# Routing from un-normalised rows and filling expert regions in DRAM group by group

## What was changed

The place of a token no longer depends on the counts of all tokens. In DRAM each expert has a region of 2048 rows, and a token goes to the next free row of its expert's region (`dest`), which is known as soon as its own group is routed (`carried`, `so_far`, `ranks`, `place`). Each tile is scattered there by an indirect DMA of GpSimd (`scatter`), 16 in all, four each for the four groups; a row now also holds its token number. Slots are read back by plain DMAs of SyncE at an address that it loads from `slot_at`, and rows beyond an expert's count are masked by `valid`. All regions, 8 x 2.1 MB, are filled with zeros first, by eight DMAs that ScalarE issues in the first attention group. The one-hot matmuls, the copy of rows in token order and the gathers go.

Routing transposes `x2` itself, multiplies by router weights from which each column's mean is taken (`rw_mid`), and multiplies the products by rstd. The head scales are no longer a power on GpSimd, but exp(-0.5 ln v) on ScalarE and one Newton step on GpSimd. The loops over pairs and slots are written out. Blank lines are left out of the diff.

```diff
-AHEAD = RING - 2
+ROWS_HELD = 7
...
-ROW = 2 * D
+ROW = 2 * D + 1
+REGION = TOK
...
+    sorted_rows = nc.dram_tensor("sorted_rows", (E * REGION, ROW), F32, kind="Internal").ap()
...
-            with sp.Fori(0, PAIRS) as p:
-                sp.wait_ge(rows_copied, p + 1)
-                sp.dma_start(normed_rows.rearrange("(t p) c -> p t c", p=P)[:, bass.ds(2 * p, 2)],
-                             srow[:, bass.ds(2 * p, 2)]).then_inc(rows_out, 16)
+            sp.wait_ge(slot_at_ready, 1)
+            sp.wait_ge(rows_out, 16 * TILES)
+            for i in range(SLOTS):
+                s = i % ROWS_HELD
+                at = sp.value_load(slot_at[0:1, i:i + 1], min_val=0, max_val=E * REGION - P)
+                reach(sp, y_ready, i - ROWS_HELD + 1)
+                sp.dma_start(frow[:, s], sorted_rows[bass.ds(at, P), :]).then_inc(frow_in[s], 16)
...
+            def scatter(g, tiles):
+                pool.wait_ge(numbers_set, 1)
+                pool.wait_ge(zeros_out, 16 * E)
+                pool.wait_ge(dest_ready, g + 1)
+                if g < GROUPS - 1:
+                    pool.wait_ge(x2_ready, 2 * g + 2)
+                else:
+                    pool.wait_ge(x2_late, 1)
+                    pool.wait_ge(x2_ready, PAIRS - 1)
+                for t in tiles:
+                    t += g * G
+                    pool.indirect_dma_start(sorted_rows, bass.IndirectOffsetOnAxis(ap=dest[:, t:t + 1], axis=0),
+                                            srow[:, t], None, bounds_check=E * REGION - 1,
+                                            oob_is_err=False).then_inc(rows_out, 16)
+            def newton(p, pp):
+                r, t = h_guess[:, pp], h_term[:, pp]
+                pool.wait_ge(h_guess_ready, p + 1)
+                nc.gpsimd.tensor_tensor(t, r, r, ALU.mult).then_inc(newton_step, 1)
+                pool.wait_ge(newton_step, 3 * p + 1)
+                nc.gpsimd.tensor_tensor(t, t, h_var[:, pp], ALU.mult).then_inc(newton_step, 1)
+                pool.wait_ge(newton_step, 3 * p + 2)
+                nc.gpsimd.tensor_scalar(t, t, -0.5, 1.5, ALU.mult, ALU.add).then_inc(newton_step, 1)
+                pool.wait_ge(newton_step, 3 * p + 3)
+                nc.gpsimd.tensor_tensor(h_scale[:, pp], t, r, ALU.mult).then_inc(h_scale_ready, 1)
             def pair(p, pp, last=False):
+                if there(p - 2):
+                    newton(p - 2, pp)
+                if p == PAIRS - 2:
+                    scatter(0, (0, 1))
+                if p == PAIRS - 1:
+                    scatter(0, (2, 3))
                 if there(p - 2):
                     add_heads(p - 2, pp, p - 1, p - 1)
-                if there(p - 1) and not last:
-                    pool.wait_ge(h_var_ready, p)
-                    root(h_scale[:, 1 - pp], h_var[:, 1 - pp], PH).then_inc(h_scale_ready, 1)
...
-                    root(z_rstd[:, pp], z_var[:, pp], 2).then_inc(z_rstd_ready, 1)
+                    root(z_rstd[:, p - 2], z_var[:, pp], 2).then_inc(z_rstd_ready, 1)
...
             pair(PAIRS - 1, 1, last=True)
+            scatter(1, (0, 1))
             add_heads(PAIRS - 1, 1, PAIRS, PAIRS - 1)
-            def gather(i, s):
-                pool.wait_ge(tile_token_set, i + 1)
...
-                pool.indirect_dma_start(frow[:, s], None, normed_rows, bass.IndirectOffsetOnAxis(ap=tile_token[:, s:s + 1], axis=0),
-                                        bounds_check=TOK - 1, oob_is_err=False).then_inc(frow_in[s], 16)
+            scatter(1, (2, 3))
+            for g in range(2, GROUPS):
+                scatter(g, range(G))
...
             def store(i, s):
                 pool.wait_ge(y_ready, i + 1)
...
-            for t in range(TILES - POOL_ROWS, TILES):
-                nc.gpsimd.tensor_scalar(in_row[:, t], nth_row[:], pos_row[:, t:t + 1], None, ALU.is_equal).then_inc(last_rows_ready, 1)
-            pool.wait_ge(rows_out, 16 * PAIRS)
-            for i in range(AHEAD):
-                gather(i, i)
-            with pool.Fori(0, ROUNDS) as k:
-                for s in range(RING):
-                    store(k * RING + s, s)
-                    gather(k * RING + s + AHEAD, (s + AHEAD) % RING)
...
+            for i in range(SLOTS):
...
+                if i == 9:
+                    act.wait_ge(zero_row_set, 1)
+                    for e in range(E):
+                        act.dma_start(sorted_rows[e * REGION:(e + 1) * REGION].rearrange("(p k) c -> p k c", p=P),
+                                      zeros[:].unsqueeze(1).to_broadcast([P, REGION // P, ROW])).then_inc(zeros_out, 16)
...
-            def normed(p, pp):
-                act.wait_ge(zn_ready, 2 * p + 2)
-                apart(act, act_tick)
+            def head_scale(p, pp):
+                act.wait_ge(h_var_ready, p + 1)
+                reach(act, h_scale_ready, p - 1)
+                nc.scalar.activation(h_log[:, pp], h_var[:, pp], ACT.Ln).then_inc(h_log_ready, 1)
+                act.wait_ge(h_log_ready, p + 1)
+                nc.scalar.activation(h_guess[:, pp], h_log[:, pp], ACT.Exp, scale=-0.5).then_inc(h_guess_ready, 1)
+            def turned_rows(p):
                 act.wait_ge(zn_turned, p + 1)
+                pp = p % 2
                 copy(zn_t[:, pp], zt_b[:, 256 * pp:256 * pp + 256]).then_inc(zn_t_ready, 1)
-                copy(srow[:, bass.ds(2 * p, 2), 0:D], zn[:, pp]).then_inc(rows_copied, 1)
...
+                    if k == 0 and there(p - 2):
+                        head_scale(p - 2, pp)
+                    if k == 1 and there(p - 3):
+                        turned_rows(p - 3)
...
             def z_normalise(p, pp):
                 dve.wait_ge(z_rstd_ready, p + 1)
                 for k in range(2):
-                    V.tensor_scalar(zn[:, pp, k], x2(p, k), z_mv[:, pp, k, 0:1], z_rstd[:, pp, k:k + 1], ALU.subtract,
-                                    ALU.mult).then_inc(zn_ready, 1)
+                    to = srow[:, bass.ds(2 * p + k, 1), 0:D].rearrange("p o d -> p (o d)")
+                    V.tensor_scalar(to, x2(p, k), z_mv[:, pp, k, 0:1], z_rstd[:, p, k:k + 1], ALU.subtract,
+                                    ALU.mult)
             def route(g, source=logit_b):
                 vl.begin()
                 dve.wait_ge(logits_made, g + 1)
+                dve.wait_ge(z_rstd_ready, 2 * g + 2)
+                rstd = z_rstd[:, 2 * g:2 * g + 2].rearrange("p a t -> p (a t)")
                 k = vl.add(V.tensor_tensor(logit[:], source[:, 0:G * E].rearrange("p (t e) -> p t e", t=G),
-                                           rb_all[:].unsqueeze(1).to_broadcast([P, G, E]), ALU.add))
+                                           rstd.unsqueeze(2).to_broadcast([P, G, E]), ALU.mult))
+                vl.wait(dve, g, k)
+                k = vl.add(V.tensor_tensor(logit[:], logit[:], rb_all[:].unsqueeze(1).to_broadcast([P, G, E]), ALU.add))
                 vl.wait(dve, g, k)
...
-                V.tensor_tensor(onehot[:, bass.ds(G * g, G), :], low, l_idx[:].unsqueeze(2).to_broadcast([P, G, E]),
-                                ALU.is_equal).then_inc(routed, 1)
+                k = vl.add(V.tensor_tensor(onehot[:, g % 2].rearrange("p e t -> p t e"), low, l_idx[:].unsqueeze(2).to_broadcast([P, G, E]),
+                                           ALU.is_equal))
+                vl.wait(dve, g, k)
+                V.tensor_tensor_scan(so_far[:, g % 2].rearrange("p e t -> p (e t)"), const("reset"),
+                                     onehot[:, g % 2].rearrange("p e t -> p (e t)"), 0.0, ALU.mult, ALU.add).then_inc(counted, 1)
+                V.tensor_scalar(region[:, g % 2], l_idx[:], float(REGION), float(E * REGION), ALU.mult, ALU.add).then_inc(routed, 1)
                 vl.end()
+                if g < GROUPS - 1:
+                    dve.wait_ge(counted, g + 1)
+                    V.tensor_tensor(carried[:, (g + 1) % 2], carried[:, g % 2], so_far[:, g % 2, :, G - 1:G].to_broadcast([P, E, G]),
+                                    ALU.add).then_inc(carried_ready, 1)
+            def place(g):
+                dve.wait_ge(ranked, g + 1)
+                dve.wait_ge(routed, g + 1)
+                rank = rank_b[g][:, rank_at:rank_at + G * E].rearrange("p (e t) -> p t e", e=E)
+                step(V.tensor_tensor(mine[:], rank, onehot[:, g % 2].rearrange("p e t -> p t e"), ALU.mult))
+                step(V.tensor_reduce(rank_of[:], mine[:], X, ALU.add))
+                V.tensor_tensor(dest[:, g * G:g * G + G], rank_of[:], region[:, g % 2], ALU.add).then_inc(dest_ready, 1)
+            def step(ins):
...
+                    if k == 1 and p % 2 == 1 and p >= 5:
+                        place((p - 5) // 2)
...
-                if pp == 1 and there(g - 2):
+                if pp == 0 and there(g - 2):
...
+            V.scalar_tensor_tensor(rw_mid[:], hx_b[0][:, 0:E], -1.0 / D, rw[:], ALU.mult, ALU.add).then_inc(rw_mid_ready, 1)
...
-            route(GROUPS - 3)
+            route(GROUPS - 2)
```

(170 more changed lines are left out.)

183 lines of the change are left out of this document (67 added, 116 removed).

## What the kernel has to compute

```
# x, ctx: (32, 64, 128) = 2048 tokens of 128; 16 heads of 8, then 8 heads of 16; 8 experts, 512 hidden
x = x + attention(layernorm(x))
x = x + mlstm(layernorm(x), ctx, ctx)       # decayed scores; each head's output normalised, times norm_w
z = layernorm(x)                            # (z - mean) * rstd, no weights
logits = z @ gate_W + gate_b                # (2048, 8)
top1 = argmax(logits, axis=-1)
for e in range(8):
    mask = (top1 == e)[:, None]
    h = gelu(z * mask @ W1[e] + b1[e])      # exact gelu
    out = out + (h @ W2[e] + b2[e]) * mask
return x + out
```

## The kernel as it stood

| | |
|---|---|
| time, median of 3 | 277.44 us (276.75 to 277.69) |
| profiled execution: its own time, its span | 275.1 us, 273.3 us |
| busy PE, DVE, ACT, POOL | 80%, 66%, 49%, 57% of the span |
| chain that ended last, by engine | PE 39%, DVE 24%, issue 13%, DMA 11%, POOL 7%, ACT 3% |
| of it: landing of the scatters to the output | 7% |
| power on 128x16 (`h_scale`, L416), GpSimd, x6 | 2.9 us each |
| scatter to the output, issue to landing, median | 2.3 us |
| first 2 MB of expert weights, issue to landing | 9.7 us |

### Profiler output for the unedited kernel

How to read it: one execution, slowest core, us unless ns; L and a number is a source line. 1 busy time by engine, 2 the same in 40 slices (tenths; PEclk the granted TensorE clock), 3 DMA queues, 4 the chain that set the end, 5 groups by cost and what they waited for, 6 DMA issues and landing times.

```text
span 273.3 us, 6335 instructions
## 1 busy us (share of the span) xinstructions
PE 218.5 (80%) x1961; PEld 178.9 (65%) x1962; DVE 180.4 (66%) x512; ACT 134.4 (49%) x308; POOL 157.0 (57%) x152
## 2 busy tenths in 40 slices
PE   0867987899999999979998997816136999889870
PEld 0435766678877988767886785705026898788760
DVE  2679999997999899877567989885771222222210
ACT  1203745943554257755575753513005876766630
POOL 3149949029705952483147886850066577777742
PEclk9999999999999999999999999965556999999996
DMA  6699600000010001000000111111203121111000
GB/s 222 168 195 357 183 1 2 14 28 4 1 35 3 0 0 41 2 0 0 2 0 5 38 41 38 41 40 38 77 0 99 47 71 53 58 57 53 21 16 0
DMA packets 16829, 14.02 MB, mean 51 GB/s; under 512 B 7005, under 2 KB 13844, under 8 KB 16804
## 3 DMA queue, kind: packets, MB, share of 16 engines
q1 hardware_dynamic: 14964, 10.55, 13.5%
q0 software_dynamic: 1840, 3.16, 4.0%
HBM read 11.46 MB, written 3.60 MB: 55 GB/s over the span
## 4 chain that ended last, share of the span: by engine, by line
PE 39%; DVE 24%; issue 13%; DMA 11%; POOL 7%; ACT 3%; SPq 1%; POOLq 1%; DVEq 0%; ACTq 0%
PE bank L1358 33%; DMA out<-v_blk,tile_token 7%; PE bank L1418 3%; DVE smax L972 3%; DMA xall<-in_x 2%; DMA k_slot<-normed_rows,tile_token 2%; DVE prob L976 2%; DVE xn L1159 2%; POOL h_scale L416 1%; DVE d_lhs L1192 1%; POOL out L586 1%; ACT d_rhs L613 1%; POOL rot L422 1%; PE bank L1453 1%; POOL k_slot L579 1%
## 5 line engine op out<-in xcount | busy, mean ns | idle before, releaser
L622 ACT ACTIVATE prob<-prob 128x512 f32<-128x512 f32 x32 | 20.2, 630 | 36.4 <-DVE prob L976 36.1
L1358 PE MATMUL bank<-k_slot,q_part 128*128 128x256 f32 x128 | 34.6, 394 | 4.0 <-DVE k_slot L1098 2.7
L832 ACT ACTIVATE prob<-bank,b_t 128x128 f32<-128x128 f32 x92 | 26.3, 368 | 11.4 <-PE bank L1358 11.3
L586 POOL DMA_INDIRECT out<-v_blk,tile_token x23 | 23.2, 1011 | 12.5 <-DVE tile_token L1317 5.3
L579 POOL DMA_INDIRECT k_slot<-normed_rows,tile_token x23 | 23.8, 1035 | 8.6 <-issue 6.4
L1327 DVE TENSOR_TENSOR v_blk<-bank,k_slot 128x128 f32<-128x128 f32 x23 | 6.7, 291 | 30.0 <-PE bank L1358 30.0
L1358 PEld LDWEIGHTS bank<-k_slot,q_part 128*128 128x128 f32 x128 | 21.8, 189 | 7.0 <-issue 4.9
L1358 PEld LDWEIGHTS bank<-v_blk,prob_t 128*64 128x64 f32 x512 | 21.7, 137 | 6.3 <-issue 4.4
L1358 PE MATMUL bank<-w_sb,prob 128*128 x184 | 24.5, 276 | 0.6 <-ACT prob L832 0.5
L1358 PE MATMUL bank<-v_blk,prob_t 128*64 128x18 f32 x512 | 23.3, 213 | 1.0 <-ACT prob_t L613 1.0
L972 DVE TENSOR_REDUCE smax<-bank 128x8 f32<-128x512 f32 x32 | 21.9, 683 | 2.6 <-PE bank L1358 2.5
(11 more groups left out here) (192 smaller groups left out, 509.0 us busy)
## 6 DMA issues: line engine op xcount, KB each, us to landing
w_sb<-in_L_ffn_W SPq DMA_DIRECT2D x1, 2048.0 KB, 9.7
normed_rows<-srow SPq DMA_DIRECT2D x8, 256.0 KB, 2.2
ctx_tok<-in_ctx SPq DMA_DIRECT2D x4, 256.0 KB, 2.7
ctx_v<-in_ctx SPq DMA_DIRECT2D x2, 512.0 KB, 6.4
xall<-in_x SPq DMA_DIRECT2D x1, 768.0 KB, 6.4
cst<-constants SPq DMA_DIRECT2D x1, 692.5 KB, 4.4
k_slot<-normed_rows,tile_token POOLq DMA_INDIRECT x23, 2.8
out<-v_blk,tile_token POOLq DMA_INDIRECT x23, 2.3
```

What stands on the lines that cost most here:

```text
L586: pool.indirect_dma_start(out_rows, bass.IndirectOffsetOnAxis(ap=tile_token[:, s:s + 1], axis=0), f_out[:, s, :], None, bounds_check=TOK - ...
L622: nc.scalar.activation(prob[:, i % 4], prob[:, i % 4], ACT.Exp, scale=HD ** -0.5).then_inc(exped, 1)
L832: o = nc.scalar.activation(f_hid[:, s, f], bank[s % 2][:, f], ACT.Gelu, bias=b1_t[:, bass.ds(e * FC + c, 1)])
L1358: mm = lambda o, a, b, start=True, stop=True: T.matmul(o, a, b, start=start, stop=stop, skip_group_check=True)
```

## Forecast, written ahead of the run

It took GpSimd's 2.65 us a slot, against TensorE's 2.20, to hold the expert stage. Terms -6 + 1 + 1 - 2 + 3, about -3 us, and half a microsecond more from dropped loops, gave 273.9 us, range 267 to 284.

## Measured

New time over old: 1.247, so slower.

The changed kernel takes 346.3 us (342.98 to 352.3, 4 runs), the kernel before beside it 277.31 us: ratio 1.247, 95% interval 1.234 to 1.259, 69 us slower. The forecast was 273.9 us, 267 to 284.

A forecast was written before the change was run, and what follows sets the result against it.

The forecast's parts named there:

- the price of an issue: First attention group: ScalarE's eight fill issues at 0.43 us each, up to 3.5 us, of which 3 us counted as loss.
- The strongest counter-case: First attention group: ScalarE's queue fills up; waiting for two of eight fills stalls attention some 19 us, time near 293 us.
- the expert stage: Expert slots: without GpSimd's gathers, outputs follow at TensorE's 2.20 us, ending at 261.1 us instead of 267.1, 6 us less.
- The stretch between: Ahead of the experts, pairs and routing: +1 us later rows, +1 us scatters, -2 us powers taken off GpSimd.
- +1 for later rows: Behind the last routing: eight scatters, landing and load bring the experts' first rows near 207.3 us instead of 206.3.
- +1 for scatters: GpSimd: scatters of earlier groups ahead of its last additions may cost 1 us.
- -2 for the power: GpSimd: powers of 2.9 us leave it, two of them on the chain, giving about 2 us back.

## Review

### Why the prediction was wrong

**The main cause.** The changed kernel is 69 us slower (ratio 1.247) because ScalarE, which computes on the chain of the first attention group, also had to issue the eight fills of zeros, 2048 short runs each, and its queue stood still until the earlier ones had drained: 62.3 us, from 52 to 114 us. TensorE, waiting for a copy of ScalarE, was idle for 62.2 us. With the same fills issued by SyncE the kernel took 283.3 us, a ratio of 1.018 to the kernel before instead of 1.247. With only four of them on ScalarE its queue was held for 22.7 us and the kernel took 303.8 us.

**Step that failed: the price of an issue.** The prediction priced the eight issues at 0.43 us each, 3.5 us in all, and counted 3. That price was read from the issue of one 2 MB load, which had no other such transfer ahead of it. Measured were 0.67, 2.24 and six times about 9.8 us. The strongest counter-case named exactly this, a queue that fills up, but supposed a wait for two fills (19 us, 293 us); six had to be waited for, all but about two of the eight. A hint was in the profile of before: one issue of SyncE behind two loads of 2048 short runs each took 2.17 us instead of 0.43, and where those two loads have 4096 runs together, the eight fills have 16384. Six fills at the 9.7 us that 2 MB took to land would have been 58 us (an estimate).

The Trainium skill, in "DMA: Bandwidth & Descriptors", section "Issuing engines are not separate DMA queues", says that initiating DMAs on several engines saves only sequencer time, "which is usually small relative to the DMA itself". For these fills the trace differs: an issue took 9.8 us, as long as the DMA engines needed to drain a whole fill. The same section says that the DMAs of all issuing engines run on the same 16 DMA engines and interleave; the trace agrees: a context load that SyncE issued at 54.4 us, amid ScalarE's fills, took 11.9 us to land, and the next two, issued when the fills had landed, 2.8 and 3.3 us.

**What the queue ran out of.** Not bytes, and not DMAs. With each partition's 16 rows as one run of 16.4 KB, 128 runs a fill instead of 2048, the eight issues took 8.4 us together for the same 16.8 MB, and the kernel took 295.0 us (ratio 1.055). What is left is the number of runs ahead in the queue; the long runs also drain twice as fast and come from another buffer, and no run varied the number of runs alone. How many the queue holds is not measured; about two fills of 2048 were accepted before issues became slow. With four fills on ScalarE and four on SyncE, ScalarE's queue was held for 22.7 us, as two fills accepted and two waited for give.

**The stall costs more than itself.** Cross-attention began 70.4 us late for 62.3 us of held queue. The granted clock fell to 0.5, the lower of TensorE's two levels (1.2 GHz), while TensorE had nothing to do, and was still at 0.5 from 118 to 126 us, when TensorE was busy throughout: its first four matmuls took 3.78 us instead of 1.98. From these matmuls to the start of cross-attention TensorE is busy for nearly the whole time, and the time goes with the clock:

| kernel | queue of ScalarE held | from these matmuls to cross-attention | granted clock in it | more than before | length x missing clock |
|---|---|---|---|---|---|
| before | 0 | 69.0 us | 1.00 | | |
| four fills on ScalarE | 22.7 us | 71.2 us | 0.97 | 2.1 us | 2.1 us |
| eight fills in long runs | 8.4 us | 76.4 us | 0.90 | 7.4 us | 7.6 us |
| changed | 62.3 us | 76.5 us | 0.89 | 7.5 us | 8.4 us |

The last column is an estimate from the two beside it, and it comes out near the loss; the loss does not go by how long the queue was held. No run held the clock up to separate the two. Why the clock recovered sooner in one kernel than in another is open.

**Step that was right: the expert stage.** The prediction had 6 us less from outputs at 2.20 us throughout, once GpSimd no longer gathers rows and gathers no longer wait for stores. Measured: outputs 2.20 to 2.21 us apart from the third to the twenty-first, where the kernel before needs 2.5 us on average behind its fourth, and first transpose to last output 54.1 us instead of 60.8, 6.7 us less. The end behind the last output gave 0.7 us more. Whether GpSimd's time or the wait for stores had held the outputs up is not separated, as the change takes both away.

**Step that failed: the stretch between.** The prediction had the pairs and the routing come out even (+1 for later rows, +1 for scatters, -2 for the power). Measured in the changed kernel: +10.1 us, of which 8.8 before the last `z_var` and 1.3 behind it. (`z_var` is the variance for the last layer norm, made once for each pair and once for the last two together.) The 1.3 is near the forecast of 1 for later rows. The 8.8 falls into two halves: 4.5 us in the last three gaps between one `z_var` and the next, where scatters stand, and 4.3 us before them, where none does. The first half is mostly the scatters of the first two groups, priced at 1 us, which GpSimd issues directly ahead of the additions that the next statistics wait for: with all scatters moved behind the last addition (fills from SyncE in both) these three gaps were 4.0 us shorter together and the first transpose came 3.0 us earlier, but the time of the whole kernel did not move beyond its spread. The second half is open. The 2 us expected from taking the power off GpSimd did not appear: with the power put back (fills from SyncE) the kernel was not slower (ratio 1.011, interval 1.004 to 1.018, against 1.018, interval 1.004 to 1.031), and the gaps ahead of the scatters still took 3.5 us more than in the kernel before, at a granted clock of 1.00 in both, so that the clock is not their cause either. Nothing speaks for TensorE's wait for `x2` in the middle of a pair: with these transposes later as well the kernel was not faster (ratio 1.017). The lengthened routing on VectorE was not tried alone.

**What is left of the change.** With the fills issued by SyncE it is still 0.4 to 3.1% slower than the kernel before: the expert stage gains 6.7 us, the pairs and the routing lose more.

### What to carry to other kernels

Count the runs, not only the bytes, of a DMA before giving it to an engine that computes: here two fills of 2048 short runs were issued within 3 us, and from the third on each issue cost the drain time of a whole fill, 9.8 us. Such fills belong to an engine that has nothing on the chain; long runs per partition shorten the hold, to 8.4 us here, but still left the kernel 5.5% slower. And an issue in the trace of before that is longer than its neighbours is the place to look for that limit, by following it to the full number of transfers.

### What was not expected of the hardware

Zeros from one 1028-byte row repeated 16 times per partition went to DRAM at about 215 GB/s; the same bytes as runs of 16.4 KB went at 406 to 444 GB/s. The two differ in their source buffer too, so the run length is the likely cause and not the shown one. And one issue of 128 long runs still took up to 1.285 us on ScalarE while others were outstanding, against 0.395 us for the shortest of the eight.
